# One hybrid layer on one core: the last stages' weights, the shift and the transposes are issued at other places of the attention stage

### What does this kernel compute?

```python
def _mha(x, w_in, b_in, w_out, b_out, num_heads):
    qkv = x @ w_in.T + b_in
    q, k, v = jnp.split(qkv, 3, axis=-1)          # 16 heads of 8
    ...
    scores = jnp.einsum('...qhd,...khd->...hqk', q, k)
    probs = jax.nn.softmax(scores, axis=-1)
    out = jnp.einsum('...hqk,...khd->...qhd', probs, v).reshape(lead + (L, E))
    return out @ w_out.T + b_out
def _L0_attn_a_ref(x, ...):                       # x: (8, 256, 128) float32
    g = _mha(x, w_in_g, b_in_g, w_out_g, b_out_g, 16)            # over 256 tokens
    xb = x.reshape(Bn, Sn // 16, 16, E)
    l = _mha(xb, w_in_l, ...).reshape(Bn, Sn, E)                 # in windows of 16 tokens
    return jnp.concatenate([g, l], axis=-1) @ w_f.T + b_f

x = x + _L0_attn_a_ref(_layernorm(x), ...)
x = x + _L0_ffn_ref(_layernorm(x), ...)
x = x + _L0_attn_b_ref(_layernorm(x), ...)
x = x + _L0_ffn_ref(_layernorm(x), ...)
```

### What does the change do?

The load of the later weights (`rest`) moves from chunk 2 of half 12 to chunk 3, behind the store and the load of the sums of sequence 5. The `shift`, `row` and `place` of half v+1 are issued right behind the first two exponentials of half v, ahead of the rest of its first chunk; before, `shift` came at the end of the first chunk, and `row` and `place` behind the exponentials of the second. The transposes of units 2 and 3 come two chunks later than their normalisation.

```diff
--- before.py
+++ after.py
@@ -209,14 +209,14 @@
     add = lambda v, c, *ev: more.setdefault((v, c), []).extend(ev)
     for p in range(1, UNITS):
         if p > 1:
-            add(p - 1, 0, ("normalise", p), ("xt", p))
+            add(p - 1, 0, ("normalise", p))
+            add(p - 1, 2, ("xt", p))
         for n, part in enumerate("kqv"):
             if p > 1:
                 add(4 * (p - 1), 1 + n, ("proj", 2 * p, part))
             add(4 * (p - 1) + 1, 3 + n, ("proj", 2 * p + 1, part))
     for v in range(4, HALVES, 2):
         add(v - 3, 0, ("diagonal", v))
-    add(12, 2, ("rest",))
     add(1, 4, ("weights",))
     add(3, 2, ("biases",))
     for v in range(HALVES):
@@ -228,6 +228,7 @@
         add(2 * b + 3, 4, ("r_load", b))
         add(2 * b + 3, 6, ("scale", b))
         add(2 * b + 4, 2, ("fuse", b))
+    add(HALVES - 4, 3, ("rest",))
     add(HALVES - 1, 3, ("pack", HALVES - 2))
 
     ev = [("awake", 12), ("xt", 0), ("proj", 1, "k"), ("proj", 1, "q"), ("take", 1, "k"), ("proj", 0, "k"), ("take", 1, "q")]
@@ -235,7 +236,7 @@
     ev += [("std", p) for p in range(1, UNITS)] + [("awake", 6)] + maxima(0) + [("proj", 1, "v"), ("minus", 0), ("shift", 0), ("row", 0)]
     ev += [("load", 0), ("place", 0), ("take", 1, "v"), ("diagonal", 2), ("store", 1), ("store", 0)]
     ev += [("normalise", 1), ("awake", 14)] + maxima(1)[:5] + [("awake", 6)]
-    held, due = [], []
+    held, due, turn = [], [], {}
     for v in range(HALVES):
         spread = maxima(v + 2) if v + 2 < HALVES else []
         if v == 0:
@@ -246,6 +247,8 @@
         for c in range(chunks[v]):
             ev += [("exp", v, c, 0), ("exp", v, c, 1)] + held
             held = []
+            if c == 0 and v >= 1:
+                ev += turn.pop(v, [])
             ahead = spread[2 * c:2 * c + 2] if v else spread[(0, 2, 5, 8)[c]:(2, 5, 8, 11)[c]]
             if c + 1 < chunks[v]:
                 ahead = ahead[:1] + [("st", v, c + 1, 0)] + due + ahead[1:] + [("st", v, c + 1, 1)]
@@ -265,8 +268,8 @@
                     else:
                         ev.append(("take",) + e[1:])
             for e in extra:
-                if e[0] in ("evac", "place") and v + 1 < HALVES:
-                    held += [("row", e[1])] * (e[0] == "place") + [e]
+                if e[0] == "evac" and v + 1 < HALVES:
+                    held.append(e)
                 elif e[0] != "proj":
                     ev.append(e)
         if v == 0:
@@ -274,10 +277,10 @@
             for part in "kqv":
                 ev += [("proj", 2, part), ("take", 2, part)]
             ev.append(("minus", 2))
-            more.setdefault((1, 0), [])[:0] = [("shift", 2), ("place", 2)]
+            turn[1] = [("shift", 2), ("row", 2), ("place", 2)]
         elif spread:
             ev.append(("minus", v + 2))
-            more.setdefault((v + 1, 0), [])[:0] = [("shift", v + 2), ("place", v + 2)]
+            turn[v + 1] = [("shift", v + 2), ("row", v + 2), ("place", v + 2)]
     tail = [ev_ for key in sorted(more) for ev_ in more[key]]
 
     last = UNITS - 1
```

### Where does the old version spend its time?

How to read it: one execution, slowest core, us unless ns; L and a number is a source line. 1 busy time by engine, 2 the same in 40 slices (tenths; PEclk the granted TensorE clock), 3 DMA queues, 4 the chain that set the end, 5 groups by cost and what they waited for, 6 DMA issues and landing times. The chain is left out here.

```text
span 462.1 us, 9238 instructions
## 1 busy us (share of the span) xinstructions
PE 404.0 (87%) x3422; PEld 238.2 (52%) x3422; DVE 282.1 (61%) x699; ACT 247.7 (54%) x495; POOL 112.1 (24%) x152
## 2 busy tenths in 40 slices
PE   5788798899989999999689899989899989779990
PEld 4565455556555656555353632374555556563330
DVE  7846655466737485564345548589546486763846
ACT  6333545557556566655466866576532522225664
POOL 8370605816070240600011000004732112200000
PEclk9998899899999999999799999989999999999996
DMA  7795874466865677568121040000000000003003
GB/s 222 208 223 145 248 197 131 123 152 196 225 193 120 158 230 240 146 149 265 55 72 52 1 91 1 1 0 1 1 1 0 1 2 1 2 7 84 1 0 92
DMA packets 38044, 46.68 MB, mean 101 GB/s; under 512 B 4976, under 2 KB 28912, under 8 KB 37424
## 3 DMA queue, kind: packets, MB, share of 16 engines
q1 hardware_dynamic: 37136, 45.31, 35.9%
q10 hardware_dynamic: 864, 0.79, 0.6%
HBM read 25.93 MB, written 18.58 MB: 96 GB/s over the span
## 5 line engine op out<-in xcount | busy, mean ns | idle before, releaser
L794 ACT ACTIVATE a_probs<-a_st 128x512 f32<-128x512 f32 x192 | 106.9, 605 | 62.3 <-PE a_st L843 35.4
L689 DVE TENSOR_REDUCE a_mx<-a_work 128x2 f32<-128x512 f32 x128 | 83.7, 686 | 36.2 <-PE a_work L929 36.0
L929 PE MATMUL a_work<-a_kst,a_qbd 128*128 128x256 f32 x256 | 61.5, 326 | 2.0 <-DMA a_qbd<-scratch_parts 1.2
L610 POOL TENSOR_SCALAR w_rest<-const,a_own_head 128x256 f32<-128x256 f32 x56 | 50.8, 928 | 43.7 <-PE a_work L826 21.1
L843 PE MATMUL a_st<-a_qbd,a_kst 128*128 128x512 f32 x128 | 52.8, 430 | 9.9 <-DMA a_qbd<-a_mrow 5.7
L929 PEld LDWEIGHTS a_work<-a_kst,a_qbd 128*128 128x128 f32 x256 | 43.3, 195 | 32.3 <-DVE a_mx L689 20.6
L863 PE MATMUL a_pv<-a_probs,a_vx 128*32 128x256 f32 x512 | 42.2, 402 | 0.1
L620 POOL TENSOR_TENSOR a_o_nrm<-a_o_val,a_o_rec 128x512 f32<-128x512 f32 x7 | 9.0, 1279 | 117.6 <-DMA a_o_rec<-scratch_r 66.7
L843 PEld LDWEIGHTS a_st<-a_qbd,a_kst 128*128 128x128 f32 x128 | 24.4, 198 | 14.9 <-DMA a_qbd<-a_mrow 7.1
L1591 DVE TENSOR_TENSOR r_masked<-r_s,const 128x1024 f32<-128x1024 f32 x16 | 19.4, 1214 | 18.6 <-PE r_s L1725 18.6
L847 PE MATMUL a_st<-a_qbd,a_kst 128*128 128x512 f32 x64 | 27.7, 467 | 1.3 <-DMA a_qbd<-a_mrow 0.9
(11 more groups left out here) (211 smaller groups left out, 731.7 us busy)
## 6 DMA issues: line engine op xcount, KB each, us to landing
a_kst<-scratch_parts SPq DMA_DIRECT2D x16, 512.0 KB, 4.5
a_qbd<-scratch_parts SPq DMA_DIRECT2D x32, 128.0 KB, 4.3
a_qbd<-scratch_parts SPq DMA_DIRECT2D x32, 120.0 KB, 5.8
scratch_o<-a_o_raw SPq DMA_DIRECT2D x7, 512.0 KB, 2.8
scratch_parts<-a_khi SPq DMA_DIRECT2D x12, 256.0 KB, 3.0
scratch_parts<-a_qhi SPq DMA_DIRECT2D x12, 256.0 KB, 4.1
f_xp<-ln_xt SPq DMA_DIRECT2D x4, 512.0 KB, 5.3
a_o_rec<-scratch_r SPq DMA_DIRECT2D x7, 256.0 KB, 3.5
```

The costliest lines, as they stand in the source:

```text
L610: ins = nc.gpsimd.tensor_scalar(kbd[:, h, :], k_all[:, at:at + HT], own_head[:, h:h + 1], None, ALU.mult)
L689: nc.vector.tensor_reduce(mx[:, AJ * qt + j:AJ * qt + j + 2, g], bank[:, :].rearrange("p (h k) -> p h k", h=2), AX_X, ALU.max).then_inc(ma ...
L794: nc.scalar.activation(probs[n % 4][:, 512 * half:512 * (half + 1)], st[m % 3][:, :], ACT.Exp, scale=A_SCALE).then_inc(probs_ready, 1)
L929: ins = pe.matmul(bank[:, HT * i:HT * (i + 1)], q[:, g, j + i, at:at + P], k[:, g, HT * b:HT * (b + 1)], start=True, stop=True)
```

### What were the times without the change?

| what | value |
|---|---|
| time, median of 3 (lowest to highest) | 466.62 us (464.94 to 469.03) |
| profiled execution, its own time | 464.19 us |
| its span | 462.1 us |
| PE, DVE, ACT, POOL busy | 404.0, 282.1, 247.7, 112.1 us |
| global half 7, from its first scores to those of half 8 | 136.67 to 151.10 us |
| load of the later weights (`w_rest`, 1271 KB), issue to landing | 10.2 us |
| granted TensorE clock, 212 to 227 us and 227 to 240 us | 0.86, 0.90 |
| the same, 188.7 to 203 us | 1.00 |

### Did it help?

The edit cost 1.5% of the run time.

The kernel after takes 473.4 us, the median of 4 runs (471.2 to 480.3); beside it the kernel before took 465.8 us. The ratio is 1.015, with a 95% interval of 1.010 to 1.020: slower by 7.6 us, where 6 us less had been forecast.

A forecast was written before the change was run, and what follows sets the result against it. TensorE was taken to bound the attention stage, stopped mostly by a few waits. The terms -6.8 + 1.5 - 2 + 0.9 = -6.4 us gave 460.2 us from 466.6, with a range of 455 to 466 us.

The forecast's parts named there:

- weights' load behind the store of the sums: Half 13: ScalarE's and TensorE's waits go, -6.8 us; half 14's shift and sequence 5's reciprocals queue behind the load, +1.5 us.
- transposes two chunks later: TensorE's 3.7 us of waits for normalised tokens go, but VectorE's own work stays and its maxima come as late: -2 us.
- shift: stand-stills less the waits for placed rows: Behind first scores: 1.1 us stand-still in six local halves, 6.6 us, less 5.7 us of waits for placed rows: +0.9 us.
- ScalarE's wait for the store: In half 13 ScalarE waits 5.6 us for the store of sequence 5's sums before it may evacuate half 12; claimed to go.
- The size of the stand-still: Directly behind a local half's first scores TensorE waits 1.1 us, from scores' end at 99.1 to last `minus` at 100.2 us.
- the one stall of 4.2 us: In half 13 TensorE waits 4.2 us for probabilities, behind ScalarE's wait for the store, and its clock falls.
- its worst case: Load delays half 14's shift some 5 us, clock falls there; seven stalls cost 8 us, transposes give nothing: about 469 us.

### Why was the prediction wrong?

The main cause of the slowdown is the shift directly behind a half's first scores, where TensorE comes to it before VectorE has finished `minus`, the negated maxima that the shift turns: with it put back alone, and the other two parts kept, the kernel took 458.2 us, and with it moved alone 481.4 us, against 466.1 us before. It costs 15 us. About two thirds of that is the clock of TensorE, which in most executions falls to 1.2 GHz for the rest of a local half once TensorE has stood still waiting for VectorE. With four matmuls of the identity issued into each stand-still of a local half, and the shift hardly earlier for it (1.79 us behind the first scores of half 12, where it was 1.88), the kernel took 462.7 us, 10 us less than after.

| step, as forecast | forecast | measured |
|---|---|---|
| weights' load behind the store of the sums | -6.8 + 1.5 us | -4.8 us, 466.1 to 461.4, moved alone |
| transposes two chunks later | -2 us | -3.1 us, 461.4 to 458.2, added to that |
| shift: stand-stills less the waits for placed rows | +0.9 us | +4.5 us, 458.2 to 462.7, with the stand-stills filled |
| the clock behind the stand-stills | not in the sum | about +10 us, 462.7 to 473 |

- The load of the weights. The forecast was that ScalarE's wait for the store goes, that half 13 loses its 6.8 us, and that 1.5 us come back because half 14's placed rows queue behind the load. With that part alone half 13 took 16.0 us instead of 21.2, and the placed rows came 1.85 us late. Without that late arrival half 13 would have taken 14.1 us. Right in mechanism and in size.
- The transposes. The forecast said that TensorE's 3.7 us of waits for normalised tokens go, but only 2 us are saved. The difference of two kernels gives 3.1 us, but the intervals of their ratios (0.988 to 0.997 and 0.980 to 0.990) overlap, and it wasn't run by itself. In the trace of the two together those waits went, and TensorE waited 2.2 us for probabilities in half 1 instead, behind a ScalarE that waited 3.4 us for the store of a projection; the forecast knew of no such wait.
- The size of the stand-still. The forecast had TensorE stand still 1.1 us in each local half. The rows show 1.25 us as a rule; but in some halves it is 2.3 us, since one step of `minus` takes 1.25 us instead of 0.17. The trace of before had such a step too, of 1.21 us, during half 14. The forecast also said that global halves have their maxima long before. They do, but VectorE still has projections or a residual sum to finish before it comes to `minus`. In the profiled execution of after the shift waited 2.2, 1.5, 1.3 and 0.8 us in the global halves 1, 5, 9 and 11, 5.7 us where nothing was forecast, and 8.4 us in the six local halves, where 6.6 were. With a few others, one of 1.5 us already there before, its waits are 16.1 us in 13 places. The step that failed here was to look at when the maxima are there, and not at when VectorE, in its own order, is through with `minus`. It cost some 4 us (4.5 against 0.9).
- The step that turned the forecast gain into a loss: idle time of TensorE was priced at its own length, 1.1 us for 1.1 us. The forecast used the clock only for the one stall of 4.2 us, where the trace of before showed it, and in its worst case. In the profiled execution of after TensorE stood still in the six local halves 2 to 12, for 1.1 to 2.3 us, and in five of them the clock then fell; half 12 took 14.1 us, against 9.0 us with the shift at its old place. A local half without a fall takes at most 1.6 us more.
- Which of the two it is, is shown by one kernel at two speeds. Two executions of the kernel after waited 16.1 and 15.8 us for `minus` and took 480.3 and 462.0 us; the five local halves 4 to 12 took 67.7 us in the first and 54.0 us in the second, where the clock stayed at 1.00. They took 53.8 us with the stand-stills filled and 49.6 us with the shift at its old place. The forecast of 460.2 us was close to what the kernel does when the clock holds, which it did in one of eight executions (mean granted clock 0.974); the other seven took 471 us and more, at 0.958 and less.

The page "TensorE: Matmul & The Clock Gate" of the Trainium skill, in its section on HAM oscillation, describes a kernel that falls back to half clock over and over because waits cut up its matmuls. The traces here agree, with a granted clock of 0.64 to 0.78 in four local halves; its example has longer waits, of 3 to 5 us for a DMA, where 1.25 us preceded a fall here. Its Part 1 says of the clock's first rise that its moment varies from run to run. Falls in the middle of a kernel that come in one execution and not in the next would fit that, but the page doesn't state it, and no run here shows that the two have one cause.

What stays open is why the same stand-still lowers the clock in one execution and not in another, and whether the matmuls around it matter. In the execution of 480.3 us the stand-stills of the global halves, of 0.8 to 2.2 us, brought no fall, while those of five local halves, of 1.25 us and more, did; what sets the two kinds of halves apart wasn't tested. In the kernel of 458.2 us, with the shift at its old place, the wait for `minus` alone was added at the same point of the local halves: it then took 467.0 us (460.7 to 473.9); in its trace the five added waits of up to 1.2 us brought no fall, and the two falls in local halves came after waits of 2.1 and 2.2 us for placed rows. No run shows where the limit lies.

### What carries over to other kernels?

Don't put an instruction of a dense TensorE stream ahead of the work that covered the latency of its input: the transfer that it feeds may start earlier, but the stand-still is paid, and possibly again as a lower clock on what follows. When a change trades waits at one point for waits at another, price each new one as idle time plus a possible fall, and check in the input engine's own order when it is done, not when its data are there. If such a wait can't be moved, matmuls issued into a bank that is about to be overwritten can keep the clock up: here they were worth 10 us of 473.

### What did the runs show of the hardware?

Behind a stand-still of 1.25 us the granted clock fell to 1.2 GHz for some 10 us (half 12 of the execution of 480.3 us), and one of 2.34 us brought no fall in another execution of the same kernel (half 10 of that of 462.0 us). So one trace can't price such a wait.

A step of `minus` on VectorE took 1.21 to 1.27 us instead of 0.17 in five of the eight traces, each time while GpSimd ran a multiplication of 128x512 elements out of SBUF. The timeline of the second profiled execution of after, at the start of half 10:

```profile
181.98 0.18 DVE L716 SCALAR_TENSOR_TENSOR a_ml<-a_mx,a_ml 128x16 fp32r<-128x16 f32 x1
182.16 1.26 POOL L623 TENSOR_TENSOR a_o_nrm<-a_o_val,a_o_rec 128x512 f32<-128x512 f32 x1 [15.01 <-issue]
182.19 1.25 DVE L715 TENSOR_SCALAR a_ml<-a_mx 128x16 fp32r<-128x16 f32 x1
```

The two begin and end together, and TensorE's wait grows from 1.25 to 2.34 us. The page "SBUF — State Buffer" of the Trainium skill says in its terms that the two engines share a port pair which one of them holds for a whole instruction while the other is fully blocked. These rows fit that; that this VectorE instruction wanted the shared ports isn't shown, and no run took the GpSimd instruction away.
